# Graph attention layer: small extra matrix products in the edge loop

## The diff under test

In each step of the edge loop but those with u = 1 and u = 7 of a turn, TensorE gets five products of the identity (64 columns of weights, 256 columns streamed, bf16) ahead of the edge product and five more ahead of the sums. They wait for nothing and write to partitions 64 to 127 of a bank, where nothing reads.

```diff
+WARM = 5
...
+        unread_ps = spare_ps[P // 2:P, 2 * P:4 * P]
...
+        ident_bf = ident[:, :].bitcast(BF16)
...
+                    filled = u in (1, 7)
+                    if not filled:
+                        keep_warm(WARM)
                     if u + 2 < left:
                         edge_product(t, u, 2)
+                    if not filled:
+                        keep_warm(WARM)
                     sum_range(t, u)
                     if u + 2 < left:
                         spread_q(t, u, 2)
...
+            def keep_warm(count):
+
+                for _ in range(count):
+                    pe.matmul(unread_ps, ident_bf[:, 0:P // 2], ident_bf, start=True, stop=True)
```

## What the kernel has to compute

```python
Q = (x @ WQ).reshape(N, H, dh)
K = (x @ WK).reshape(N, H, dh)
V = (x @ WV).reshape(N, H, dh)
Eh = (edge_attr @ WE).reshape(-1, H, dh)
score = K[src] * Q[dst] / jnp.sqrt(jnp.float32(dh)) * Eh
score = jnp.exp(jnp.clip(score.sum(-1, keepdims=True), -5.0, 5.0))
wV = jax.ops.segment_sum(V[src] * score, dst, num_segments=N)
Z = jax.ops.segment_sum(score, dst, num_segments=N)
h = x + (wV / (Z + ATTN_EPS)).reshape(N, D)
# h: batch norm over the nodes; then out = layernorm(x + h)
```

## The kernel as it stood

| quantity | value |
| --- | --- |
| median time of 3 runs | 2181.0 us (2180.89 to 2190.05) |
| time of the profiled execution | 2185.5 us |
| span of the profiled execution | 2183.4 us |
| TensorE (PE) busy | 1788.9 us, 82% |
| VectorE (DVE) busy | 1744.5 us, 80% |
| GpSimd (POOL) busy | 1619.2 us, 74% |
| ScalarE (ACT) busy | 810.6 us, 37% |
| mean granted TensorE clock | 0.751 of full speed |
| gathers of the ring (L563) on GpSimd | 1613, mean 949 ns |
| largest shares of the chain that ended last | PE 40%, DVE 37%, issue 14% |

### One profiled run, no edit

How to read it: one execution, slowest core, us unless ns; L and a number is a source line. 1 busy time by engine, 2 the same in 40 slices (tenths; PEclk the granted TensorE clock), 3 DMA queues, 4 the chain that set the end, 5 groups by cost and what they waited for, 6 DMA issues and landing times.

```text
span 2183.4 us, 39920 instructions
## 1 busy us (share of the span) xinstructions
PE 1788.9 (82%) x10883; PEld 1544.8 (71%) x10883; DVE 1744.5 (80%) x3732; ACT 810.6 (37%) x1876; POOL 1619.2 (74%) x1700
## 2 busy tenths in 40 slices
PE   8877888888878877877877977877888888888796
PEld 7766677677667766766766766766677776776685
DVE  5498878878788788887887878878788787887967
ACT  2443433433333333343333333334334333333416
POOL 7577777777777777777777777777777777777745
PEclk9988767767777778686786777778777677677758
DMA  9767666656666666666665666666666666666654
GB/s 356 255 215 230 202 197 201 213 183 210 214 194 206 198 204 208 204 208 191 210 215 173 214 210 202 202 208 202 201 201 210 187 209 215 194 204 195 220 199 118
DMA packets 190911, 451.89 MB, mean 207 GB/s; under 512 B 91470, under 2 KB 99102, under 8 KB 176800
## 3 DMA queue, kind: packets, MB, share of 16 engines
q0 software_dynamic: 78960, 214.67, 32.7%
q1 hardware_dynamic: 111792, 235.81, 32.1%
HBM read 420.34 MB, written 29.98 MB: 206 GB/s over the span
## 4 chain that ended last, share of the span: by engine, by line
PE 40%; DVE 37%; issue 14%; DVEq 5%; POOL 1%; DMA 1%; ACT 1%; SPq 0%; POOLq 0%; ACTq 0%
PE agg_ps L848 11%; PE aux_ps L861 8%; DVE kq L1170 8%; DVE ssum L1173 8%; PE eh_ps L840 7%; DVE kq L1164 6%; DVE ring L1021 5%; PE agg_ps L851 4%; DVEq L1100 3%; PE qe_ps L830 3%; DVE z_live L1122 2%; PE aux_ps L744 2%; DVE z_live L1126 2%; DVE onehot L1096 1%; DVE acc L1112 1%
## 5 line engine op out<-in xcount | busy, mean ns | idle before, releaser
L563 POOL DMA_INDIRECT ring<-kv_rows,src_t x1613 | 1530.8, 949 | 506.6 <-issue 481.0
L840 PE MATMUL eh_ps<-we_sb,ea 128*128 128x128 f32 x3322 | 619.5, 346 | 173.6 <-DVE kq L1170 168.3
L848 PE MATMUL agg_ps<-onehot,ring 128*128 128x42 f32 x3322 | 535.1, 322 | 185.2 <-DVE ring L1021 184.8
L840 PEld LDWEIGHTS eh_ps<-we_sb,ea 128*128 128x128 f32 x3322 | 549.3, 250 | 192.7 <-DVE kq L1170 100.0
L848 PEld LDWEIGHTS agg_ps<-onehot,ring 128*128 128x128 f32 x3322 | 521.2, 239 | 224.3 <-issue 192.1
L642 ACT ACTIVATE qe_ps<-sclip 128x32 f32<-128x32 f32 x416 | 83.6, 201 | 1261.5 <-DVE sclip L1175 1254.6
L1164 DVE TENSOR_TENSOR kq<-ring,qe_ps 128x512 f32<-128x512 f32 x416 | 279.5, 672 | 241.6 <-PE qe_ps L830 172.4
L1170 DVE TENSOR_TENSOR kq<-kq,eh_ps 128x512 f32<-128x512 f32 x416 | 285.9, 687 | 45.6 <-DVE kq L1164 0.4
L636 ACT ACTIVATE ohT<-ohT,ones 126x512 bf16<-126x512 bf16 x416 | 300.2, 722 | 13.5
L1173 DVE TENSOR_REDUCE ssum<-kq 128x32 f32<-128x512 f32 x416 | 285.0, 685 | 14.2
L634 ACT ACTIVATE ohT<-rel_wide,minus_w 126x512 bf16<-126x512 bf16 x416 | 294.9, 709 | 0.0
(11 more groups left out here) (153 smaller groups left out, 1058.9 us busy)
## 6 DMA issues: line engine op xcount, KB each, us to landing
ea<-in_edgeT SPq DMA_DIRECT2D x104, 1024.0 KB
rel_wide<-rel_rows SPq DMA_DIRECT2D x104, 512.0 KB, 4.8
ring<-kv_rows,src_t POOLq DMA_INDIRECT x1613
q_win<-q_rows SPq DMA_DIRECT2D x416, 31.5 KB
kv_rows<-ring SPq DMA_DIRECT2D x24, 512.0 KB, 12.3
q_rows<-q_st SPq DMA_DIRECT2D x27, 360.0 KB
ring<-in_xT SPq DMA_DIRECT2D x12, 512.0 KB, 8.0
xq<-in_xT SPq DMA_DIRECT2D x25, 240.0 KB, 3.2
```

What stands on the lines that cost most here:

```text
L563: pool.indirect_dma_start(out=kv[:, s, j, :], out_offset=None, in_=kv_rows, in_offset=bass.IndirectOffsetOnAxis(ap=src_t[:, n * TILES + j: ...
L840: last = pe.matmul(eh_ps[s % 2][:, j * P:(j + 1) * P], ea[:, s % EARS, j * P:(j + 1) * P], we_sb[:, :], start=True, stop=True)
L848: pe.matmul(msg_ps[s % 2], kv[:, room_of(s), j, D:KV], onehot[:, s % 8, j, :], start=(j == 0), stop=(j == tiles_of(n) - 1))
```

## Forecast, written ahead of the run

GpSimd's gathers were taken to bound the edge loop at 5.0 us per group, 2,080 us for 416 groups. Removing the backlog at the end gave 2181 - 5 = 2176 us; the forecast was 2177 us, range 2171 to 2230 us.

## On the chip

The edit cost 0.78% of the run time.

The changed kernel took 2203.5 us (median of 10 runs, 2195.5 to 2209.3), the kernel before beside it 2183.9 us (10 runs, 2180.4 to 2190.1). The ratio is 1.0078, with a 95% interval of 1.0058 to 1.0098: slower by about 0.8%. The profiled execution of the changed kernel took 2200.6 us, with a span of 2198.5 us. Lines behind the inserted ones have moved: L840 is now L843, L848 L851, L851 L854, L830 L833, L861 L864, L1164 L1177 and L563 L566; the new products, called fillers here, are L907.

The account below looks back on a forecast made before the run.

Parts of the forecast that it names:

- GpSimd sets the pace of the edge loop: Edge loop: four gathers of 0.949 + 0.30 us make 5.0 us per group, 2,080 us for 416 groups.
- 4.75 us, still under 5.0, so they are hidden behind the gathers: Edge loop at full clock: a TensorE step of 3.25 us plus 1.5 us of fillers stays under the gathers' 5.0 us.
- the clock should be high for most of the loop: Edge loop: the new products fill TensorE's gaps, so its clock stays high for most of the loop.
- the backlog at the end gone: End of the edge loop: last group begun about 7 us after the last gather; less 2 us landing, 5 us won.
- The way to a slower time: Edge loop: clock still falls, half-clock steps take 8.0 us; one in eight gives about 2245 us; slower by over 0.5%: 0.27.

## Looking back

### Why the prediction was wrong

The forecast was 2177 us, with a range of 2171 to 2230 us, and most of the chance (0.67) on a difference within 0.5%; slower by more than that had 0.27. The time rose by 0.8%, to 2203.5 us. It lies in the range, on the other side of the kernel before. The inserted products are called fillers here; a turn is 16 steps, u = 0 to 15.

**Main cause.** In the middle of every turn, at full clock, ten fillers in two runs raise TensorE's time for a step from 2.50 to 4.16 us. VectorE needs 3.9 us there. The time that the fillers took was no longer hidden. It lengthened VectorE's steps 3, 5 and 7 by 1.1 us a turn together, and TensorE lost the lead over VectorE with which it used to begin the turning of z, the sums of the scores, in step 7 (2.3 us, now 0.2); from VectorE's step 8 to its step 9, which waits for work behind that turning, a turn took 0.8 us more. With the fillers left out of steps 2 to 6 as well, the kernel took 2184.4 us beside 2181.7 us of the kernel before: all but some 3 us of the loss of 20 us was gone. With the ten in one run ahead of the edge product (3.85 us a step) it took 2186.6 us, and with thirteen in one run there (4.17 us) 2214.3 us.

**"GpSimd sets the pace of the edge loop."** Wrong, and it is the root of the wrong sign. That its gathers follow each other without a gap shows that GpSimd is never held up, not that others wait for it. In the kernel before, VectorE waited for gathers for 3.9 us in all. It began the loop some 50 us behind them and gained 1.7 us in each turn of 80 us, until it was 7 us behind at the end. All of that time TensorE and VectorE set the end, as the chain of waits (PE 40%, DVE 37%) said. GpSimd's pace is a bound just below, which only caps a gain: the kernel without fillers in the steps 1 to 7 had turns of 77.8 us up to turn 18, ran into it, and ended no earlier than the kernel before.

**"4.75 us, still under 5.0, so they are hidden behind the gathers."** This step failed. The 5.0 us are what four gathers take. VectorE's steps have nearly the same mean, 78.3 us over 16, but two of them take 9 us and one nearly 8 (the turning of z, its move, the attention of the finished nodes). The others take VectorE 3.6 to 4.3 us, and one 5.0, and TensorE may run ahead by two steps at most. The fillers were put at 1.5 us and took 1.66. The step itself was put at 3.25 us, by taking the 26 instructions of a window for one step (the launch has 10,883 for 416 groups, also 26), where such a step has 22 (8, 8, 2 and 4); it took 2.50. The sum, 4.75 us, was 0.6 us above the measured 4.16, and still it was the 5.0 us beside it that misled.

**"the clock should be high for most of the loop."** Right: 0.907 in the mean, against 0.751. What failed is what it was worth. It shortened three of VectorE's steps, by 1.2 us a turn together, and the turning of z by 1.3 us, which the lost lead ate up; in the steps 10 and 11 VectorE needs the same 3.92 and 3.58 us at either clock.

**"the backlog at the end gone."** It grew, from 7 to 27 us.

**The way to a slower time** was that the clock still falls, and that steps at half clock then cost 8.0 us. It does fall about twice a turn, for 379 us in all, and the one step with ten fillers in two runs that lay wholly at half clock took 7.5 us; one without fillers takes 4.67. A fall inside the turning of z cost as much as 2 us in that turn (11.0 us from VectorE's step 8 to 9, in place of about 8.9 with z turned at full clock). But with the fillers taken out of steps 2 to 6 the kernel was at half clock for longer, 563 us, and was 19 us faster. The time was taken from TensorE mostly at full clock.

The spacing of the fillers can also be had from the Trainium skill, "TensorE: Matmul & The Clock Gate", section "Back-to-back issue gap": it gives an isolated product of 256 columns 262 cycles at 2.4 GHz, from which an estimate is 109 ns. The trace agrees: inside a run at full clock the starts of the changed kernel's fillers are 133 ns apart after the first and then 109. What a run costs above that is told below.

### What to carry to other kernels

Before an engine is given work to keep its clock up, compare its own time with the other engine's in each stretch of the loop, not with the mean of the loop: a mean of 5.0 us hid steps of 3.6 us. An engine that never waits is not thereby the one that paces; follow how far its consumer is behind it from the first turn to the last, and see which of the two closes on the other. Idle time between short steps can be the lead that pays for the next long one, and a higher clock is worth nothing where the other engine sets the step at either clock.

### What the runs showed that was not expected

A run of fillers between products of another type has a price of its own, about 0.3 us at full clock. A step without fillers takes TensorE 2.50 us, with ten in two runs 4.16 and with ten in one run 3.85 ahead of the edge product or 3.90 ahead of the sums: a second run of the same ten costs 0.26 to 0.31 us. With 109 ns a filler and 0.29 us a run the sum is 3.52 us for two and two (measured 3.51), 3.88 for ten in one run (3.85 and 3.90), 4.17 for five and five (4.16) and 4.21 for thirteen in one run (4.17). In the changed kernel's timeline of the weight loads, the load of the next f32 product has a gap before it behind each run:

```profile
1062.86 0.47 PEld L907 LDWEIGHTS spare_ps<-ident 128*64 128x64 bf16 x5
1063.53 0.97 PEld L843 LDWEIGHTS eh_ps<-we_sb,ea 128*128 128x128 f32 x8 [0.20 <-issue]
1064.62 0.47 PEld L907 LDWEIGHTS spare_ps<-ident 128*64 128x64 bf16 x5
1065.28 0.97 PEld L851 LDWEIGHTS agg_ps<-onehot,ring 128*128 128x128 f32 x8 [0.20 <-issue]
```

In the kernel before, where TensorE works without a wait, the same two loads have no gap before them (at 1041.79 and 1042.68). That this gap is most of the 0.3 us is argued from these rows and was not tried; the two weight loads could be compared with fillers in f32.

The clock fell while TensorE had no idle time. Windows of the changed kernel (stretch, its us, then busy us of PE, PEld, DVE, ACT and POOL, granted clock, DMA share, GB/s):

```profile
1055.00:1075.00 20.00, 20.00 (x152) 15.97 (x150) 18.53 (x42) 9.79 (x24) 15.13 (x17) 0.96 0.64 193
1075.00:1095.00 20.00, 20.00 (x135) 16.55 (x135) 14.00 (x28) 5.79 (x14) 15.12 (x17) 0.83 0.66 218
```

TensorE is busy for 20.00 of 20.00 us in both. In the second the clock is 0.83 in the mean; what it did before the fall was the turning of z, 32 instructions of 8 columns each (at full clock from 1079.52, and the edge product at 1083.61 takes 2.00 us in place of 1.16). The Trainium skill, "TensorE: Matmul & The Clock Gate", section "What's actually happening", says that the clock follows how busy the array has been of late. These rows agree only if "busy" there is not the busy time of the profile. That the turning brought the fall about is not shown: no run changed it alone.
